# Three reorderings in a fused attention and ternary feed-forward kernel: an earlier turn back of the scales, later ScalarE roundings, and five products moved behind the last transform

**Trace summary.** The page is one execution under the profiler, slowest core; times in us unless marked ns, Lnnn a source line. Parts: engine busy times, 40 slices in busy tenths (PEclk is TensorE's granted clock), DMA queues, the critical chain, the costliest instruction groups (busy, mean ns, idle before and its releaser), DMA issues.

```text
span 476.9 us, 9055 instructions
## 1 busy us (share of the span) xinstructions
PE 462.6 (97%) x3110; PEld 300.7 (63%) x3130; DVE 393.7 (83%) x765; ACT 293.1 (61%) x465; POOL 210.9 (44%) x314
## 2 busy tenths in 40 slices
PE   8999999999999999989999999999999999999997
PEld 8665656666566434458954569864468874469664
DVE  4889988788968739868998977999895999889892
ACT  4478886677768677887547517653616653648470
POOL 4245455988887544555005834202925300930000
PEclk9999999999999999999999999999999999999999
DMA  7999120121012114000100551000362110153086
GB/s 221 318 349 346 40 54 11 23 57 25 13 41 95 19 32 160 1 1 13 23 11 1 100 145 33 20 13 0 66 121 77 24 23 0 22 90 68 0 135 219
DMA packets 68183, 35.90 MB, mean 75 GB/s; under 512 B 50288, under 2 KB 62960, under 8 KB 68144
## 3 DMA queue, kind: packets, MB, share of 16 engines
q1 hardware_dynamic: 67728, 34.61, 28.2%
q10 hardware_dynamic: 416, 0.79, 0.6%
HBM read 19.26 MB, written 4.19 MB: 49 GB/s over the span
## 4 chain that ended last, share of the span: by engine, by line
PE 67%; DVE 19%; issue 8%; DMA 2%; POOL 1%; ACT 1%; SPq 1%; DVEq 0%; POOLq 0%
PE ps L836 18%; PE ps L611 10%; PE ps L594 9%; PE ps L637 6%; PE ps L887 6%; PE ps L864 5%; PE ps L654 4%; DVE y_split L1373 4%; DVE mz L1412 2%; PE ps L619 2%; DVE f_max L1339 2%; DVE wst L1398 2%; DMA wst<-q_b 2%; PE ps L691 1%; DVE st L1189 1%
## 5 line engine op out<-in xcount | busy, mean ns | idle before, releaser
L836 PE MATMUL ps<-wst 128*128 128x512 bf16 x499 | 111.1, 379 | 1.7 <-DMA wst<-q_b 1.2
L1226 DVE TENSOR_REDUCE reg<-ps 128x4 f32<-128x512 f32 x128 | 81.9, 684 | 25.2 <-PE ps L611 24.3
L611 PE MATMUL ps<-reg 32*128 32x256 f32 x512 | 86.7, 400 | 0.9 <-DMA reg<-in_k_t 0.4
L961 ACT ACTIVATE reg<-ps 128x1024 f32<-128x1024 f32 x64 | 65.4, 1022 | 35.5 <-PE ps L619 35.3
L836 PEld LDWEIGHTS ps<-wst 128*128 128x128 bf16 x512 | 49.4, 98 | 59.7 <-issue 1.7
L556 POOL TENSOR_TENSOR reg_rest<-reg_rest,z_sc 128x1024 f32<-128x1024 f32 x24 | 47.3, 2009 | 86.9 <-DVE z_sc L1436 86.9
L1093 ACT ACTIVATE wst<-wst 128x512 f32<-128x512 f32 x64 | 40.0, 626 | 52.3 <-DVE wst L1393 52.0
L594 PE MATMUL ps<-reg 32*128 32x512 f32 x256 | 71.9, 639 | 0.0
L864 PE MATMUL ps<-had_f,wst 128*128 128x128 f32 x512 | 67.2, 276 | 1.3 <-DVE wst L1398 1.3
L864 PEld LDWEIGHTS ps<-had_f,wst 128*128 128x128 f32 x512 | 64.1, 191 | 4.8 <-DVE wst L1398 2.2
L611 PEld LDWEIGHTS ps<-reg 32*128 32x128 f32 x512 | 58.7, 184 | 6.0 <-issue 1.0
(11 more groups left out here) (167 smaller groups left out, 750.5 us busy)
## 6 DMA issues: line engine op xcount, KB each, us to landing
wst<-in_w SPq DMA_DIRECT2D x16, 512.0 KB, 7.8
reg<-in_w SPq DMA_DIRECT2D x8, 512.0 KB, 5.0
out<-x_all SPq DMA_DIRECT2D x16, 256.0 KB, 2.2
x_all<-in_x SPq DMA_DIRECT2D x3, 1024.0 KB, 9.0
reg<-in_k_t SPq DMA_DIRECT2D x32, 32.0 KB, 2.3
reg<-in_v SPq DMA_DIRECT2D x4, 256.0 KB, 3.7
x_all<-in_x ACTq DMA_DIRECT2D x1, 512.0 KB, 4.7
reg_rest<-reg SPq DMA_TRANSPOSE x20, 3.1
```

Of the source, the lines that this page charges most:

```text
L611: last = pe.matmul(ps[:, row_banks(r) + m, 256 * g:256 * g + 256], q_t[n % 4][strip(i), P * h:P * h + P], kpad[n // CHUNK % 2][strip(i), n ...
L836: last = pe.matmul(ps[:, banks[ob % n], :], tern_gu[:, ob // 2, m, j, P * (ob % 2):P * (ob % 2) + P], q1_t[:, j, :], start=(j == 0), stop= ...
L961: act.activation(probs[:, 2 * j:2 * j + 2, :], ps[:, bank:bank + 2, :], ACT.Exp, scale=D ** -0.5).then_inc(sem("exp_done"), 1)
L1226: dve.tensor_reduce(neg_max[n % 2][:, g:g + 2, i + m, :], ps[:, row_banks(r) + m, :].rearrange("p (g a t) -> p g a t", g=2, a=2), AX_X, AL ...
```

**Starting point.**

| what | value |
|---|---|
| time, median of 3 runs (lowest to highest) | 478.74 us (478.58 to 478.85) |
| the profiled execution | 478.74 us, span 476.9 us |
| TensorE products busy | 462.6 us, 97% of the span |
| VectorE busy | 393.7 us, 83% |
| ScalarE busy | 293.1 us, 61% |
| GpSimd busy | 210.9 us, 44% |
| granted TensorE clock | digit 9 (90% or more of full speed) in every slice |
| TensorE waits for GpSimd at L754 after 240 us | 1.2 us in 2 waits, the longest 0.7 us |
| GpSimd, eight scaling operations from 331.28 us | 15.78 us |

**Reference program.**

```python
def act_quant(x):
    scale = 127.0 / jnp.clip(jnp.max(jnp.abs(x), axis=-1, keepdims=True), EPS)
    return jnp.clip(jnp.round(x * scale), -128.0, 127.0) / scale

def weight_quant(w):
    scale = jnp.clip(jnp.mean(jnp.abs(w)), EPS)
    return jnp.clip(jnp.round(w / scale), -1.0, 1.0) * scale

def h_bitlinear(x, w):
    return jnp.einsum('bsh,oh->bso', act_quant(fwht(x)), weight_quant(w))

def _L0_ffn_ref(hidden_states, w_gate, w_up, w_down):   # 512 -> 2048 -> 512
    gate = h_bitlinear(hidden_states, w_gate)
    up = h_bitlinear(hidden_states, w_up)
    return h_bitlinear(jax.nn.silu(gate) * up, w_down)

x = x + jnp.tanh(g_xattn[0]) * _L0_xattn_ref(_layernorm(x), ctx_512, ctx_512)
x = x + jnp.tanh(g_ffn[0]) * _L0_ffn_ref(_layernorm(x), w_gate, w_up, w_down)
```

**Patch.** It has three parts. `chain_back` is issued after both products of step 6 instead of between the gate and up products of step 7, and VectorE issues `chain_end` after `hidden` of step 6 instead of before it. ScalarE's two roundings follow `silu` of steps 10 and 12 instead of 9 and 11. The last five products of `project_kept(0)` are issued after the last transform instead of between its last two slices.

```diff
-        KEPT_FILL = {14: (11, 16)}
...
-        ROUND_ACT = {9: 0, 11: 1}
+        ROUND_ACT = {10: 0, 12: 1}
...
                         last.then_inc(sem(name), 1)
-                        if chain is not None and ob == 7 and m == 0:
-                            chain_back(chain)
                     if chain is not None and ob == 4:
...
                         pe.transpose(ps[0:NG, 4, 0:P], mz[:, :], ident_f[:, :]).then_inc(sem("c_t1"), 1)
+                    if chain is not None and ob == 6:
+                        chain_back(chain)
...
                                   start=False, stop=True).then_inc(sem("b2_done"), 1)
-                        if nxt is None and z in KEPT_FILL:
-                            project_kept(0, *KEPT_FILL[z])
...
             project_kept(0, 0, AHEAD)
             transform(last_u, None)
+            project_kept(0, AHEAD, NC)
             project_kept(1, 0, 3)
...
                     gate(u, ob)
...
-                    if prev is not None and ob == 7:
-                        chain_end(prev)
                     if ob > 0:
                         hidden(u, ob - 1)
...
                         if ob == 5:
                             chain(prev)
+                        if ob == 7:
+                            chain_end(prev)
```

**After the run.** The edit cost 0.52% of the run time.

| | before | after |
|---|---|---|
| time, median of 5 runs (lowest to highest) | 478.85 us (478.58 to 479.32) | 481.46 us (481.11 to 481.59) |
| ratio to before, 95% interval | | 1.0052 [1.0037, 1.0067] |
| span of the profiled execution | 476.9 us | 479.7 us |
| TensorE products busy | 462.6 us, 97% | 462.8 us, 96% |
| granted TensorE clock, mean | 1.000 | 1.000 |

A forecast was written before the change was run, and what follows sets the result against it. TensorE, 97% busy, was taken to set the pace in the three turn-back units. Two loop units at 0.6 us each, 0.9 in the third and 0.1 at the end sum to 2.2 us: 480.9 us, between 479.4 and 482.2.

The forecast's parts named there:

- the second rounding's DMA landing late for the projection: Second rounding ends about 343.9 us, its transposing DMA lands near 347.0, TensorE stands at the down projection about 345.9: wait 1 us or so.
- TensorE reaches the turn back before the scales are ready: Turn back, each of three units: TensorE is there at about 328.7 us, VectorE's chain ends at 329.24; wait some 0.6 us.
- The step's second half: Behind the turn back in each unit: nothing later in TensorE's same order makes up the some 0.6 us wait.
- the strongest way to the other side: VectorE's first rounding (2.24 us) shortens, TensorE's 0.32 us wait near each unit's end goes, DMA lands in time: about 478.5 us.
- most of it is hidden in the loop units: Two loop units: DMA wait mostly hidden by the 0.6 to 0.7 us wait for GpSimd; about 0.6 us stays per unit.
- The third turn-back unit: Third unit, no GpSimd slack at the next unit's start: the DMA wait adds about 0.3 us, making 0.9 us.
- The five products at the end: End: taking them out gives 1.1 us idle, behind the transform they fill the 0.87 us maxima wait; 0.1 us slower.

**Why the prediction was right, and which of its sizes were off.**

Three of the four units carry a turn back: two loop units and the third, which comes just ahead of the last transform.

The main cause of the loss is ScalarE's second rounding, which was moved one step later. It ends 3.29 us later in the third turn-back unit (419.71 instead of 416.42 us; 1.0 us of that is lag from earlier units, 0.5 us the wait for the scales, and the rest, 1.8 us, the later step), and the transposing DMA of its part lands only when TensorE has already waited 1.72 us for it. With the roundings alone put back the kernel fell from a ratio of 1.0052 to 1.0011, that is by about 2.0 us of the 2.6. With only the first of the two put back it stayed at 1.0051.

**Direction and time.** Forecast were 480.9 us and slower. Measured were 481.46 us, inside the range of 479.4 to 482.2. The main step, the second rounding's DMA landing late for the projection, was right; that the sum came out within 0.6 us is in part luck, since its terms erred both ways.

**TensorE reaches the turn back before the scales are ready.** Forecast was a wait of some 0.6 us per unit. Measured were 0.51 us in each of three units, 1.5 us in all. The step's second half, that nothing behind it makes this up, was wrong. With the roundings at their old places the earlier turn back and later copy together cost only about 0.7 us (479.44 us against 478.76 us with the five products alone moved). Equal events in the traces show where the rest of the 1.5 us went. The first two turn-back units grew by 0.34 and 0.38 us: a wait of 0.19 us for a later transfer inside the projection went, since TensorE came to it later anyway. The third did not grow but shrank by 0.12 us: GpSimd's scaling had shifted, VectorE's first rounding took 1.52 us instead of 2.21, and with it TensorE's waits for VectorE near the end of the unit went (0.28 us at a weight load, 0.37 us ahead of the projection). That sums to 0.6 us, near the measured 0.7. The prediction had named the shorter rounding as the strongest way to the other side. It came, but was worth less than the waits it worked against.

In the kernel as changed that help is worth little, since TensorE waits for the DMA at the end of the unit anyway. There the early turn back costs 1.3 us (481.46 less 480.16; the two were timed on different occasions, and their ratios, 1.0052 and 1.0026, say 1.2). The parts do not add up. Set against the kernel with only the products moved, the roundings cost 1.4 us by themselves (480.16 less 478.76) and the turn back 0.7 us, yet both together some 2.7 us. The surplus of 0.6 us is not much wider than the intervals of the ratios (0.4 us to either side).

**The second part's DMA is late for the projection.** Forecast were an end of the second rounding near 343.9 us, a landing near 347.0 and a wait of about 1 us. In the second turn-back unit the trace shows 344.21, 347.46 and 0.87. That most of it is hidden in the loop units also held: with the turn back in its old place and the roundings late, a loop unit took 75.13 us against 75.09 in the kernel before. The wait for GpSimd at the next input shrank from 0.57 and 0.66 us to at most 0.2, and each loop unit added 0.4 to 0.5 us where 0.6 was forecast.

**The third turn-back unit.** Here the term was mis-sized. Forecast were 0.9 us for the unit, and it added 1.72. The prediction took 3.1 us for the DMA, a median over all twenty. Here it took 3.98 us, and these 0.9 us more are about the whole miss: with 3.1 us TensorE would have waited some 0.84 us, in place of the 0.65 us that it lost to VectorE there before (an estimate from 1.72 less 0.88, and 0.28 plus 0.37), not far from the 0.3 us that the prediction set for this wait. Two things differ from the kernel before, where it took 3.04 us. The second rounding now ends after VectorE's first (418.86), so the third part is ready and its DMA is issued 1.28 us behind, on the same queue, instead of 1.56 us. That explains little, for in the second turn-back unit the distance is the same 1.28 us and the DMA took 3.23 us.

The other is an instruction load of 8 KB on another queue, which begins at 422.08 us, while the DMA is under way. The traces of all the kernels agree in this. In the five whose second rounding is late the second part's DMA met this load, 2.3 to 2.8 us behind its issue, and took 3.94 to 4.16 us; in their second turn-back unit, where it met none, it took 3.18 to 3.23 us. In the other three (the kernel before, the five products alone moved, the roundings alone put back) it had landed 0.8 to 1.2 us ahead of the load and took 3.04 to 3.19 us. With the roundings put back the third part's DMA met it instead and took 5.47 us, in the kernel before 3.31 us, so the price varies. No run moved the load alone. That it is the cause is therefore argued from these coincidences and not shown by an experiment; shown is that the next part's DMA is not enough to explain it.

**The five products at the end.** Forecast was 0.1 us slower, from 1.1 us of new idle time against 0.87 us filled. The idle time came (0.99 us) and the wait was filled, but the balance is nil: alone, the move gave 478.76 us against 478.98 us, ratio 0.9995 [0.9986, 1.0004].

The sizes erred both ways: the loop units came out at 0.9 us instead of 1.2, the third unit at 1.72 instead of 0.9, the end at -0.12 instead of 0.1. That gives 2.5 us against 2.2 forecast.

**What to carry to other kernels.**

When an operation on a lightly loaded engine is moved, follow its result to its consumer, DMA included: ScalarE was busy 61% of the time, but the step of 1.8 us by which its rounding moved used up the slack of a DMA that takes 3 to 4 us. The same lateness costs nothing where the next stage waits for something else anyway (the loop units, 75.13 us against 75.09), and most of its length where it does not (the last one). A DMA's duration, read from the median or even from the row of that very transfer, holds only for the place in time where it was read. In the kernel before this transfer took 3.04 us and landed at 419.49 us. What could have warned is what came next in the trace, an instruction load at 420.65 us, which the later transfer would meet.

**What the runs showed of the hardware.**

VectorE's rounding of 128x1024 values, the same instruction on data of the same shape, took from 0.68 to 2.24 us. It took 0.68 us once GpSimd's eight scalings were over. While they ran, the first rounding in the second turn-back unit took 2.24 us in the kernel before, 1.45 us in the changed one and 0.89 us with the turn back alone put back. What decides is how far the GpSimd operation had come when the rounding began. In the kernel before it began at 340.76 us and the scaling in work ran from 340.55 to 342.45; it ended at 343.00, 0.55 us behind that scaling. In the changed kernel the scaling ended at 342.81 and the rounding at 343.37, and with the turn back alone put back at 341.25 and 341.80. The distance is 0.55 us for every rounding that began inside a scaling, in all eight traces. The scaling behind it pays as well: it took 2.35 us (from 342.40 us in the kernel before) instead of 1.90. The Trainium skill, in SBUF — State Buffer, section "SBUF: two separate sides", says that VectorE operations in a two-port mode and GpSimd operations share a port pair under an exclusive lock, and that whoever comes second waits until the other's instruction is over. The trace agrees: the rounding got going only at the end of the scaling that it met. Such an instruction has no fixed price, and that is how a reordering on TensorE came to shorten it.

A transposing DMA of 0.26 MB (128 x 1024 values of 2 bytes) took 3.04 us from issue to landing with the next one 1.56 us behind it, 3.23 us with the next one 1.28 us behind it, and 3.94 to 4.16 us where an instruction load of 8 KB on another queue also fell into it. With the roundings put back one that met such a load took 5.47 us. Whether the load is the reason was not tried, and stays open.
